# A ternary feed-forward whose scales go into its split fp32r input, with conv taps read from PSUM and channel maxima by block

### What is the reference?

```python
def act_quant(x):
    scale = 127.0 / jnp.clip(jnp.max(jnp.abs(x), axis=-1, keepdims=True), 1e-05)
    return jnp.clip(jnp.round(x * scale), -128, 127) / scale
...
def bit_linear(x, w):          # forward value: act_quant(x) times ternary(w)
    xq = x + jax.lax.stop_gradient(act_quant(x) - x)
    wq = w + jax.lax.stop_gradient(weight_quant(w) - w)
    return jnp.einsum('bsd,hd->bsh', xq, wq)
...
h = bit_linear(x, w1)                                        # 256 -> 1024 channels
h = depthwise_conv1d(h.transpose(0, 2, 1), conv_w, conv_b)   # 3 taps along the sequence
h = jax.nn.silu(h.transpose(0, 2, 1))
return bit_linear(h, w2)                                     # 1024 -> 256
...
x = x + _L0_xattn_ref(_layernorm(x), ctx_1024, ...)          # cross attention, 16 heads, 77 keys
x = x + _L0_ffn_ref(_layernorm(x), w1, conv_w, conv_b, w2)
x = x + _L1_xattn_ref(_layernorm(x), ctx_1024, ...)
x = x + _L1_ffn_ref(_layernorm(x), ...)                      # 16 experts, top 4, and a shared one
```

### What does the change do?

- The integers in xn are multiplied by the token's factor dq1 in the pass that rounds them, and transposed as fp32 (step xsT). ScalarE copies them out as fp32r (high part), VectorE subtracts to make the low part; the first multiply takes both parts against ternary weights held as fp32r. The weights lie in the buffer of the second stream's expert weights.
- The scaling of each hidden block and its padded buffer go. ScalarE and VectorE read the three taps from PSUM; the order is now middle, left (into one of two tap buffers), right, and GpSimd adds the left one last.
- Each hidden block is transposed by TensorE, four 128x128 pieces, into bank C or D, and VectorE takes its maxima per token there; a small reduction joins the eight.
- The strings of turns of all five queues are others.

```diff
     steps = [("ln", 0), ("keys", 0), ("vals", 0), ("xT", 0), ("q", 0)]
     steps += attention(0)
-    steps += [("lnf",), ("quant",), ("qx",), ("abc",)] + [("ffh", m) for m in range(KH + 2)]
+    steps += [("lnf",), ("quant",), ("xsT",)] + [("ffh", m) for m in range(KH + 3)]
     steps += [("mx",), ("sbc",)] + [("q2", m) for m in range(KH + 1)] + [("w2", 0), ("w2", 1)]
     steps += [("ln", 1), ("keys", 1), ("vals", 1), ("xT", 1), ("q", 1)]
...
@@ -177,13 +177,12 @@
             use("D", s[:3])
         elif s[0] == "wo":
             use("B", ("wo", s[1], s[2] // 2))
-        elif s[0] == "qx":
-            use("A", s)
-        elif s[0] == "abc":
-            use("B", s)
-        elif s[0] == "ffh" and s[1] < KH:
-            use("AB"[s[1] % 2], s)
-        elif s[0] in ("mx", "gate"):
+        elif s[0] == "ffh":
+            if s[1] < KH:
+                use("AB"[s[1] % 2], s)
+            if s[1] - 3 in range(KH):
+                use("CD"[(s[1] - 3) % 2], ("mx", s[1] - 3))
+        elif s[0] == "gate":
             use("C", s)
         elif s[0] in ("sbc", "cT"):
...
@@ -328,30 +326,27 @@
                 self.probT = carve(len(BLOCKS) * P).rearrange("p (i n) -> p i n", i=len(ORDER))
                 self.att_o = carve(T * D).rearrange("p (t n) -> p t n", t=T)
                 place[0] = 0
-                assert T * D // 2 == TOK
-                self.tap = carve(TOK)
-                self.qx = self.tap.bitcast(BF16).rearrange("p (t n) -> p t n", t=T)
-                self.qxT = carve(KD * TOK // 2).bitcast(BF16).rearrange("p (k n) -> p k n", k=KD)
-                self.dq_b = carve(TOK)
-                self.sc_b = self.dq_b
+                tap_sc = carve(2 * TOK)
+                self.tap = tap_sc.rearrange("p (i b n) -> p i b n", i=2, b=NB)
+                self.sc_b = tap_sc[:, 0:TOK]
                 tanh_q2 = carve(4 * TOK)
                 self.tanh_f = tanh_q2[:, 0:2 * TOK].rearrange("p (i n) -> p i n", i=2)
-                self.amax = tanh_q2[:, 2 * TOK:3 * TOK]
                 self.q2 = tanh_q2.bitcast(BF16).rearrange("p (m n) -> p m n", m=KH)
-                self.hd = carve(2 * NB * (S + 2)).rearrange("p (i b n) -> p i b n", i=2, b=NB)
-
-                self.hid = carve((KH + 1) * TOK).rearrange("p (m n) -> p m n", m=KH + 1)
...
+                self.hid = carve(KH * TOK).rearrange("p (m n) -> p m n", m=KH)
+
+                def carve_f32r(name, n):
+
+                    at = arena_at + 4 * place[0]
+                    carve(n * TOK)
+                    return nc.alloc_sbuf_tensor_at(f"{name}{g}", [P, n, TOK], F32R, offset=at)
+
+                self.xsT_hi, self.xsT_lo = carve_f32r("xsT_hi", KD), carve_f32r("xsT_lo", KD)
                 place[0] = 0
                 self.m_tanh = carve(2 * TOK).rearrange("p (i n) -> p i n", i=2)
                 self.m_t = carve(2 * TOK).rearrange("p (i n) -> p i n", i=2)
...
@@ -391,6 +386,7 @@
             emptied = filled
         streams = [Stream(g) for g in range(STREAMS)]
+        ff_w1 = streams[-1].w_hi[:].rearrange("p s n -> p (s n)")[:, 0:KD * HID].rearrange("p (k n) -> p k n", k=KD)
         def merge(engine, program):
...
@@ -652,46 +648,42 @@
                                                   att_w[:, l, 3, k, :], start=k == 0, stop=k == KD - 1)
                         if t % 2:
                             mm.then_inc(bank_full["B"], 1)
-                    elif what == "qx":
-                        yield
-                        claim(st, "A", s)
-                        pe.wait_ge(ident_b_ready, 1)
-                        out = bank["A"][:].bitcast(BF16).rearrange("p (k n) -> p k n", k=KD)
+                    elif what == "xsT":
+                        yield
+                        transposes(st, s, st.xn, st.xs_ready, 0)
+                    elif what == "sbc":
+                        yield
+
+                        pe.wait_ge(st.sc2_ready, 1)
+                        claim(st, "D", s)
                         for t in range(T):
-                            pe.wait_ge(st.qx_ready, t + 1)
+                            mm = nc.tensor.matmul(bank["D"][:, t * P:(t + 1) * P], st.inv2[:, t:t + 1].to_broadcast([P, P]), ident[:],
+                                                  start=True, stop=True)
+                        mm.then_inc(bank_full["D"], 1)
+                    elif what == "ffh":
+                        m = s[1]
+                        if m < KH:
+                            yield
+                            b = "AB"[m % 2]
+                            if m == 0:
+                                pe.wait_ge(ternary_ready, FF_PIECES)
+
+                                both_read(st, "AB", ("xsT",))
+                            claim(st, b, s)
                             for k in range(KD):
-                                mm = nc.tensor.transpose(out[:, k, t * P:(t + 1) * P], st.qx[:, t, k * P:(k + 1) * P], ident_b[:])
-                        mm.then_inc(bank_full["A"], 1)
-                    elif what in ("abc", "sbc"):
-                        yield
-
-                        b, col, ready = ("B", st.dq1, st.dq1_ready) if what == "abc" else ("D", st.inv2, st.sc2_ready)
-                        pe.wait_ge(ready, 1)
-                        claim(st, b, s)
-                        for t in range(T):
-                            mm = nc.tensor.matmul(bank[b][:, t * P:(t + 1) * P], col[:, t:t + 1].to_broadcast([P, P]), ident[:],
-                                                  start=True, stop=True)
-                        mm.then_inc(bank_full[b], 1)
-                    elif what == "ffh" and s[1] < KH:
-                        yield
-                        m = s[1]
-                        b = "AB"[m % 2]
-                        if m == 0:
-                            pe.wait_ge(ternary_ready, FF_PIECES)
-
-                            both_read(st, "A", ("qx",))
-                        claim(st, b, s)
-                        for k in range(KD):
-                            mm = nc.tensor.matmul(bank[b][:], ff_w1[:, k, m * P:(m + 1) * P], st.qxT[:, k, :],
-                                                  start=k == 0, stop=k == KD - 1)
-                        mm.then_inc(bank_full[b], 1)
-                    elif what == "mx":
-                        yield
-                        pe.wait_ge(st.r_ready, 2)
-                        claim(st, "C", s)
-                        for t in range(T):
-                            mm = nc.tensor.transpose(bank["C"][:, t * P:(t + 1) * P], st.amax[:, t * P:(t + 1) * P], ident[:])
-                        mm.then_inc(bank_full["C"], 1)
+                                for x in (st.xsT_hi, st.xsT_lo):
+                                    mm = nc.tensor.matmul(bank[b][:], ff_w1[:, k, m * P:(m + 1) * P], x[:, k, :],
+                                                          start=k == 0 and x is st.xsT_hi, stop=k == KD - 1 and x is st.xsT_lo)
+                            mm.then_inc(bank_full[b], 1)
+                        if m - 3 in range(KH):
+                            yield
+                            n = m - 3
+                            b = "CD"[n % 2]
+                            pe.wait_ge(st.s_ready, n + 1)
+                            claim(st, b, ("mx", n))
+                            for t in range(T):
+                                mm = nc.tensor.transpose(bank[b][:, t * P:(t + 1) * P], st.hid[:, n, t * P:(t + 1) * P], ident[:])
+                            mm.then_inc(bank_full[b], 1)
                     elif what == "w2":
                         yield
                         b = "AB"[s[1]]
...
@@ -792,17 +784,18 @@
             def conv_taps(st, m):
                 b = "AB"[m % 2]
-                act.wait_ge(st.bank_free[b], st.emptied(b, ("ffh", m)))
-                nc.scalar.activation(st.hid[:, m, :].rearrange("p (b n) -> p b n", b=NB), st.hd[:, m % 2, :, 1:S + 1], ACT.Identity,
+                h = st.bank[b][:].rearrange("p (b n) -> p b n", b=NB)
+                act.wait_ge(st.bank_full[b], st.filled(b, ("ffh", m)))
+                nc.scalar.activation(st.hid[:, m, :].rearrange("p (b n) -> p b n", b=NB), h, ACT.Identity,
                                      bias=conv_b[:, m:m + 1], scale=conv_w[:, m, 1:2])
-                yield
-                if m:
-                    act.wait_ge(st.left_added, m)
-                nc.scalar.activation(st.tap[:].rearrange("p (b n) -> p b n", b=NB), st.hd[:, m % 2, :, 0:S], ACT.Copy,
-                                     scale=conv_w[:, m, 0:1]).then_inc(st.c_ready, 1)
+                if m >= 2:
+                    act.wait_ge(st.conv_ready, m - 1)
+                nc.scalar.activation(st.tap[:, m % 2, :, 1:S], h[:, :, 0:S - 1], ACT.Copy, scale=conv_w[:, m, 0:1]).then_inc(st.taps_ready, 1)
             def ff_tanh(st, m):
                 act.wait_ge(st.conv_ready, m + 1)
+                if m >= 2:
+                    act.wait_ge(st.s_ready, m - 1)
```

(132 more changed lines are left out.)

### Where does the old version spend its time?

One profiled execution on the slowest core, in us unless ns is written; L12 is line 12 of the kernel. 1 busy time (PEld: TensorE's weight loads), 2 busy tenths in 40 slices (PEclk: granted clock), 3 DMA queues, 4 the chain that ended last, 5 costly groups with the idle time before them and its releaser, 6 DMA issues.

```text
span 399.8 us, 5229 instructions; the slowest of 8 cores (394.0 to 399.8 us)
## 1 busy us (share of the span) xinstructions
PE 336.4 (84%) x1880; PEld 268.6 (67%) x1880; DVE 281.6 (70%) x532; ACT 182.5 (46%) x311; POOL 194.5 (49%) x146
## 2 busy tenths in 40 slices
PE   2889999993412456969999999999999999999995
PEld 2646888771201134448688888888888888888885
DVE  3429988868999989896687874675476566656653
ACT  1265264567544335242656544534353353545330
POOL 1565169224424722760560201535576668567582
PEclk9999999987565658787999989989999999999999
DMA  7973000600000001100211303151546643546003
GB/s 201 291 74 112 0 2 0 212 26 1 2 0 0 0 0 16 17 1 0 18 16 35 124 2 102 48 171 40 178 149 177 195 163 64 187 145 185 0 2 105
DMA packets 33445, 30.59 MB, mean 77 GB/s; under 512 B 22354, under 2 KB 25452, under 8 KB 33420
## 3 DMA queue, kind: packets, MB, share of 16 engines
q1 hardware_dynamic: 31620, 27.32, 24.7%
q10 hardware_dynamic: 1800, 2.94, 2.5%
HBM read 28.51 MB, written 1.74 MB: 76 GB/s over the span
## 4 chain that ended last, share of the span: by engine, by line
PE 65%; DVE 22%; POOL 3%; ACT 3%; issue 3%; DMA 2%; ACTq 0%; DVEq 0%; POOLq 0%
PE bank_A L737 11%; PE bank_B L737 11%; PE bank_C L751 6%; PE bank_D L751 6%; PE bank_D L625 6%; PE bank_B L651 4%; PE bank_C L611 3%; PE bank_B L598 3%; PE bank_A L598 3%; PE bank_D L579 2%; DVE arena L1120 2%; DVE mx L1114 2%; DMA att_w<-in_att_w 2%; DVE arena L1219 2%; PE bank_C L579 2%
## 5 line engine op out<-in xcount | busy, mean ns | idle before, releaser
L1373 POOL TENSOR_TENSOR u_lo<-arena,u_hi 128x512 fp32r<-128x512 f32 x34 | 49.0, 1449 | 30.3 <-ACT u_hi L922 30.2
L1250 DVE TENSOR_TENSOR w_lo<-raw_w,w_hi 128x768 fp32r<-128x768 f32 x34 | 44.2, 1305 | 26.9 <-ACT w_hi L896 26.8
L1367 POOL TENSOR_TENSOR arena<-arena 128x512 f32<-128x512 f32 x32 | 44.3, 1395 | 36.0 <-DVE arena L1266 36.0
L922 ACT ACTIVATE u_hi<-arena 128x512 fp32r<-128x512 f32 x34 | 21.3, 631 | 67.5 <-DVE arena L1278 67.4
L625 PEld LDWEIGHTS bank_D<-vals,arena 128*128 128x128 f32 (+1 forms) x320 | 40.5, 197 | 2.8 <-ACT arena L771 1.4
L771 ACT ACTIVATE arena<-bank_C 128x512 f32<-128x512 f32 (+1 forms) x48 | 24.8, 523 | 36.6 <-PE bank_C L611 36.5
L625 PE MATMUL bank_D<-vals,arena 128*128 128x51 f32 (+3 forms) x320 | 40.9, 273 | 0.7 <-ACT arena L771 0.7
L1353 POOL TENSOR_TENSOR arena<-arena 128x512 f32<-128x512 f32 x16 | 22.8, 1425 | 38.1 <-ACT arena L801 38.1
L1278 DVE SCALAR_TENSOR_TENSOR arena<-arena,bank_B 128x512 f32<-128x512 f32 x34 | 23.3, 685 | 25.5 <-POOL arena L1367 20.5
L1301 POOL TENSOR_TENSOR rstd<-var_eps,neg_half 128x4 f32<-128x4 f32 x8 | 8.6, 1073 | 60.9 <-DVE var_eps L959 60.9
L1266 DVE SCALAR_TENSOR_TENSOR arena<-arena,bank_A 128x512 f32<-128x512 f32 x34 | 23.0, 680 | 9.2 <-ACT arena L913 9.2
(11 more groups left out here) (165 smaller groups left out, 885.3 us busy)
## 6 DMA issues: line engine op xcount, KB each, us to landing
raw_w<-in_moe_w SPq DMA_DIRECT2D x34, 384.0 KB, 4.9
arena<-comb_rows SPq DMA_DIRECT2D x16, 512.0 KB, 5.0
raw_w<-in_ff_w ACTq DMA_DIRECT2D x4, 512.0 KB, 7.0
att_w<-in_att_w SPq DMA_DIRECT2D x6, 256.0 KB, 5.4
xin<-in_x SPq DMA_DIRECT2D x4, 256.0 KB, 7.3
out<-xr SPq DMA_DIRECT2D x4, 256.0 KB, 2.3
v_rows_scratch<-v_keys SPq DMA_DIRECT2D x4, 154.0 KB
v_rows<-v_rows_scratch SPq DMA_DIRECT2D x8, 72.0 KB, 2.8
```

The costliest lines, as they stand in the source:

```text
L1250: nc.vector.tensor_tensor(st.w_lo[:, n % SPLIT_SLOTS, :], st.raw[:, n % RAW_SLOTS, :], st.w_hi[:, n % SPLIT_SLOTS, :].bitcast(F32), ALU.su ...
L1367: nc.gpsimd.tensor_tensor(st.m_tanh[:, n % 2, :], st.m_tanh[:, n % 2, :], st.comb_b[:, c % 2, j, :], ALU.mult).then_inc(st.u_ready, 1)
L1373: nc.gpsimd.tensor_tensor(st.u_lo[:, n % 2, :], st.m_t[:, n % 2, :], st.u_hi[:, n % 2, :].bitcast(F32), ALU.subtract).then_inc(st.ulo_read ...
```

### What were the times without the change?

| | before |
|---|---|
| time, three runs | 399.86, 413.47, 416.41 us |
| profiled execution, its own time | 401.55 us |
| its span, slowest core | 399.8 us (394.0 to 399.8 over the cores) |
| busy share TensorE, VectorE, ScalarE, GpSimd | 84%, 70%, 46%, 49% |
| mean granted TensorE clock | 0.91 |

### What was expected?

The prediction took VectorE to bound the feed-forward stage, about 90 to 190 us, and TensorE what follows. From the fastest time, 399.9 - 13 (VectorE work) + 3 (TensorE, waits, new order) gave 390 us, range 380 to 404.

### What happened to the run time?

The edit saved 1.4% of the run time.

The changed kernel takes 394.7 us (median of five runs, lowest 394.3), the kernel before 401.2 us (median of five runs, the three shown above among them). The ratio of the two is 0.986, with an interval of 0.984 to 0.989: 5.5 us, 1.4% faster.

A forecast was written before the change was run, and what follows sets the result against it.

The forecast's parts named there:

- The stage is bound by VectorE: Feed-forward stage, about 90 to 190 us: VectorE sets the pace, busy 64.8 of 70 us from 110 to 180 us.
- The net of VectorE's passes, 13 us: VectorE in the feed-forward stage: 27.1 us of passes removed; 11.0, about 2.8 and 0.5 us added; net about 13 us less.
- TensorE's new work, feared as a second limit: Feed-forward stage: fp32r multiplies and 48 more transposes add 25 us or more to TensorE, which has about 40 idle.
- The slower end of 405 us: TensorE clock stays near half: sixteen hidden blocks cost 75 us, the stage takes 105 us instead of 100, ending at 405.
- What comes behind the stage stays: Everything after 190 us, bound by TensorE, was claimed to stay unchanged.
- The deduction of 3 us for waits: Feed-forward stage: 3 of the 13 us taken off for busier TensorE, waits on banks three engines read, and new order.

### Why the kernel became faster, and by less than forecast

**What was forecast.** From 399.9 us, 13 us less VectorE work minus 3 us for new waits: 390 us, between 380 and 404. Measured were 394.7 us, 1.4% less by the ratio. The direction and the range held; the size was 10 us forecast against 5.5 measured, and a time over 2% shorter, given 0.64, did not come. "The stage" is here the stretch from 60 us to the end of the second feed-forward product.

**The main cause of the gain is VectorE's smaller work.** In the stage VectorE is busy for 94.0 us in place of 109.5 (mean of the cores). With 11.0 us of passes put back (the maxima of each block taken twice) the kernel took 402.4 us against 394.7, as much as before the change. The redone order of turns alone brought nothing: the kernel before with the new order took 422.8 us, with the same VectorE work (109.7 us) and 37.3 us of idle time in place of 15.5. What the changed kernel takes in the whole old order was not measured.

**The stage is bound by VectorE: right, up to a point.** Between 100 and 150 us VectorE is busy for 46.5 of 50 us before and 48.1 after. In the stage it is the busiest engine. The Trainium skill says in "Perfetto Trace Analysis", section "Identifying the Most-Contended Engine", that the engine with the highest occupancy is the one to optimize first. The trace agrees in sign, and the runs give the rate: 0.57 us per microsecond added (6.3 of 11.0) and 0.35 for the change itself (5.5 of 15.5). With another 6.4 us of passes taken away (the maxima over a quarter of the channels only) the kernel took 393.8 us, 1 to 2 us less and not clear of noise: VectorE's idle time grew by 3.6 us and the stage ended 0.5 us sooner.

**The net of VectorE's passes, 13 us: right, a little low.** The scalings (11.0 us), the strided maxima (14.7) and the last maxima (1.4) went, sixteen maxima of banks (10.9) and four low halves (2.7) came. The right taps fell from 13.2 to 11.8 us with one operand in PSUM, and the two passes of the first rounding together rose from 5.1 to 7.9. That makes 12.1 us; the busy time fell by 15.5. The other 3.4 us are small differences of many passes, not taken apart here.

**TensorE's new work, feared as a second limit: it did not become one, and it was costed too high.** The new multiplies were costed at 26 to 51 us in place of 18. Their 64 durations add up to 28.6 us (core 1), since the granted clock between 100 and 150 us was 0.80 and no longer 0.58, and as they overlap one another the engine is busy with them for 20.1 us. The transposes were counted as 48 more; the change makes 56 more (64 in place of 8), and at 0.30 to 0.32 us each in place of 0.36 they still add the 17 us that were forecast, which is luck. In all, TensorE's busy time in the stage rose by 9.0 us (78.0 to 87.0), not by 25 or more. The slower end of 405 us needed a clock that stays near half, which did not happen. With the low half of the input left out the kernel took 395.7 us, no less. That is a weak test, as it took only 3.7 us off TensorE's busy time while the clock fell to 0.68, and no run took the transposes away. But TensorE is busy for 32.4 of the 50 us between 100 and 150, and VectorE for 48.1.

**What comes behind the stage stays: right.** From the last multiply of the second product to the end it was 211.2 us before and is 211.8 after.

**The deduction of 3 us for waits is the step that failed: it was 9.** VectorE's idle time in the stage rose from 15.5 to 24.4 us, so that 15.5 us less work shortened the stage by 6.6 us. The added idle time does not lie in the full stretch from 100 to 150 us. It lies ahead of 100 us (8.3 to 14.3), where TensorE is over 90% busy from 60 to 80 us, as it was before, and VectorE waits for the second stream's output projection and for the normalized input. And it lies after 150 us (3.7 to 8.1), where the first stream's statistics, transposes, query and scores follow one on the other while the second stream's scale waits behind them. The forecast took work off an engine that was 93% busy from 110 to 180 us and counted it at nearly full price over the whole stage; at its two ends VectorE waits for steps of other engines.

**Three other orders did not turn the idle time into a clear gain.** With the first stream's feed-forward let in early, as in the kernel before, the first multiply began at 82.9 us in place of 91.2 and the kernel took 396.8 and 398.8 us: the second stream fell back by 3 us. With the second stream's scale moved ahead of the first stream's projection the wait of 5.5 us went to the next turn (394.9 us). With its whole quantization moved it was down to 1.9 us, and the stage ended 0.6 us sooner (393.9 us in all, no clear gain). Whether the added idle time belongs to this order or to the chains of dependent steps stays open: another order of all the turns might give back more, and only these three were tried.

### What carries over to other kernels?

Where one engine is busy for nine tenths of a stage and the rest is dependent steps of two interleaved streams, work taken off it need not come back at nine tenths: here the change got back about a third of it, a further cut little or nothing, while work added cost nearly six tenths. Look in the windows where the engine already waits, and at what other engines do there. An order of turns that fits one set of passes need not fit another; carried over to the old passes it cost 5%. A long idle gap of the busy engine is worth filling only if the work behind it ends the stage, so follow that chain before moving turns.

### What was not expected of the hardware?

- With work taken off TensorE its clock was lower: without 32 of its multiplies the mean granted clock between 100 and 150 us was 0.68 and not 0.80, and one multiply took 0.50 to 0.53 us on seven cores and 0.57 to 0.59 on the slowest, not 0.40 to 0.49. Such a mean mixes two levels, 1.2 and 2.4 GHz: in the changed kernel (core 1) the granted clock is 0.50 to 0.52 from 100 to 108 us, 1.00 from 112 to 136, and 0.50 to 0.51 from 140 to 148. Without the low half the transposes went from 11.8 to 14.0 us of busy time (core 1).
- A VectorE pass of 128x512 with both tensors in SBUF varied much more than one that reads PSUM beside SBUF. The right tap, before and after, slowest core (duration ns min/median/max):

```profile
L975 DVE SCALAR_TENSOR_TENSOR arena<-arena,conv_w x16: 658/744/1761, 87.9 to 161.2; 128x512 f32<-128x512 f32 x16
```

```profile
L961 DVE SCALAR_TENSOR_TENSOR arena<-bank_A,conv_w,arena x8: 734/738/750, 94.3 to 134.2; 128x510 f32<-128x510 f32 x8
```

  The Trainium skill, "SBUF — State Buffer", section "Terms", says that VectorE and GpSimd take turns at one shared pair of SBUF ports, and that the loser is held for the whole instruction. The trace fits: the pass without a second SBUF tensor never took over 750 ns, and the other up to 1761; that one began at 106.8 us, inside a GpSimd pass of 106.0 to 108.0 us, which took 2.05 us where most took 1.27. That GpSimd is the reason was not tried by a run of its own.
- Even a rounding pass of 128x512 with a single SBUF input took 412 ns at its fastest and 1502 at its slowest in the changed kernel. With such passes moved beside GpSimd's, all sixteen took 12.5 us and not 10.4, most of the 2.4 us by which VectorE became busier.
